# Bringing the expert rows back: joined on Pool, and turned between the steps of the norm that follows

### What is the reference?

```python
def _L0_ffn_ref(x, router_w, expert_bias, shared_w1, ..., routed_w3):
    shared_out = ...                                   # one shared expert
    scores = jax.nn.sigmoid(x @ router_w)
    _, top_idx = jax.lax.top_k(scores + expert_bias, K)        # K = 2 of 16 experts
    gates = jnp.sum(one_hot(top_idx, E) * top_scores[..., None], axis=-2)
    ...
    return shared_out + routed_out.reshape(x.shape)    # routed_out = sum over both experts

x = x + attn_a(_layernorm(x))
x = x + ffn(_layernorm(x))        # experts(0): the change
x = x + attn_b(_layernorm(x))     # norm 10 is this layernorm; attn_b samples keys at sample_idx
x = x + ffn(_layernorm(x))        # experts(1): the change, without a norm behind it
```

### What does the change do?

SyncE loads the rows so that a partition holds four neighbouring tokens of a chunk. Pool adds the second part to the first in SBUF. TensorE turns the sum with four plain transposes, in banks 6 and 7 by turns, and VectorE adds it to the stream with the tokens put back in order. Behind the first use the gate EXP_F1 is gone: TensorE turns chunk c+1 ahead of centring chunk c, and VectorE adds chunks 0 to 2 ahead of the norm and chunks 3 to 7 between the multiplications of the norm. Pool waits for the last of these additions before it goes on to its sample positions.

```diff
--- before.py
+++ after.py
@@ -461,7 +461,7 @@
 
 
 
-        SETUP, LN0, SPLIT, STAGE_A, EXP_F1, LN_B, EXP_F2 = range(7)
+        SETUP, LN0, SPLIT, STAGE_A, LN_B, EXP_F2 = range(6)
 
 
 
@@ -513,6 +513,10 @@
         def turned(n, at, slots=False, back=False):
 
             return at + (n * (2 * NC + BATCHES) + (NC if slots else NC + BATCHES if back else 0))
+
+        def joined(n, c):
+
+            return c + (n * NC + NC)
 
         def evicted(n, at):
 
@@ -645,7 +649,7 @@
                 for c in range(NC):
                     for part in range(2):
                         first = part * TOK + c * CH
-                        sp.dma_start(yback[:, c, part], back_d[first:first + CH, :].rearrange("(t p) d -> p t d", p=P))\
+                        sp.dma_start(yback[:, c, part], back_d[first:first + CH, :].rearrange("(p t) d -> p t d", p=P))\
                           .then_inc(chunk_in[c], 16)
 
             passed(sp, STAGE_A)
@@ -1154,22 +1158,31 @@
                 for i in range(BATCHES // 4):
                     four(i, i < BATCHES // 4 - 1)
 
-            def collect(n):
-
-                for c in range(NC):
-                    pe.wait_ge(chunk_in[c], 16 + 32 * (n + 1))
-                    for t in range(4):
-                        for part in range(2):
-                            last = mm(ps[:, c, t * P:(t + 1) * P], yback[:, c, part, t, :], ident[:], start=part == 0,
-                                      stop=part == 1)
-                    last.then_inc(e_t, 1)
+            def collect(n, c):
+
+                if c > 1:
+                    pe.wait_ge(e_out, nth(e_out, routed_out(n, c - 2)))
+                pe.wait_ge(add_res, nth(add_res, joined(n, c)))
+                for t in range(4):
+                    last = nc.tensor.transpose(ps[:, 6 + c % 2, t * P:(t + 1) * P], yback[:, c, 0, t, :], ident[:])
+                last.then_inc(e_t, 1)
+
+            def collected(c):
+
+                if c == 0:
+                    collect(0, 0)
+                if c < NC - 1:
+                    collect(0, c + 1)
+                pe.wait_ge(e_out, nth(e_out, routed_out(0, c)))
 
             def experts(n):
                 tokens(n)
                 prefix(n)
                 shared(n)
                 routed(n)
-                collect(n)
+                if n:
+                    for c in range(NC):
+                        collect(n, c)
 
             def choose():
                 pe.wait_ge(gathered, 1)
@@ -1345,8 +1358,7 @@
             router(9, NC - 2)()
             router(9, NC - 1)()
             experts(0)
-            gate(pe, EXP_F1)
-            norm(10, res)
+            norm(10, res, ready=collected, hooks={"apart": None})
             gate(pe, LN_B)
             pe.wait_ge(load_t, (LAYERS + 1) * 16)
             choose()
@@ -1714,7 +1726,6 @@
             act.preload_act_table_set("natural_log_exp_and_others")
             norm(9)
             experts(0)
-            gate(act, EXP_F1)
             act.preload_act_table_set("natural_log_exp_and_others")
             norm(10)
             gate(act, LN_B)
@@ -2112,10 +2123,13 @@
                 with dve.Fori(0, BATCHES // 4 - 1) as i:
                     four(i, True)
                 four(BATCHES // 4 - 1, False)
-                for c in range(NC):
-                    dve.wait_ge(e_t, nth(e_t, turned(n, c, back=True)))
-                    V.tensor_tensor(res[:, c * CH:(c + 1) * CH], ps[:, c, :], res[:, c * CH:(c + 1) * CH], ALU.add)\
-                        .then_inc(e_out, 1)
+                for c in range(NC if n else 3):
+                    add_back(n, c)
+
+            def add_back(n, c):
+                dve.wait_ge(e_t, nth(e_t, turned(n, c, back=True)))
+                o = res[:, c * CH:(c + 1) * CH].rearrange("p (q t) -> p q t", t=4)
+                V.tensor_tensor(o, ps[:, 6 + c % 2, :].rearrange("p (t q) -> p q t", t=4), o, ALU.add).then_inc(e_out, 1)
 
             def indices():
                 dve.wait_ge(load_i, 16)
@@ -2310,8 +2324,7 @@
             norm(9, xa, added=True)
             dve.wait_ge(load_g, 32)
             experts(0)
-            gate(dve, EXP_F1)
-            norm(10, xa)
+            norm(10, xa, hooks={("before", (c - 2) // 4, (c - 2) % 4): lambda c=c: add_back(0, c) for c in range(3, NC)})
             gate(dve, LN_B)
             dve.wait_ge(load_t, (LAYERS + 1) * 16)
             choose()
@@ -2446,6 +2459,9 @@
                     for b in range(4):
                         G_.indirect_dma_start(back_d, bass.IndirectOffsetOnAxis(xslot[:, g * 4 + b, D:D + 1].bitcast(I32), 0),
                                               ys[:, g % 4, b, :], None).then_inc(rows_out[g % 4], 16)
+                for c in range(NC):
+                    pool.wait_ge(chunk_in[c], 16 + 32 * (n + 1))
+                    G_.tensor_tensor(yback[:, c, 0], yback[:, c, 0], yback[:, c, 1], ALU.add).then_inc(add_res, 1)
 
             def diagonal(t, value):
                 G_.affine_select(out=t, in_=t, compare_op=ALU.not_equal, fill=value, base=0, pattern=[[-1, P]],
@@ -2497,7 +2513,7 @@
                 weight_parts(winh, winl, M("win"), l * 3 + 4, win_set)
             gate(pool, STAGE_A)
             experts(0)
-            gate(pool, EXP_F1)
+            pool.wait_ge(e_out, nth(e_out, routed_out(0, NC - 1)))
             pool.wait_ge(idx_ready, 1)
             samples = [pool.value_load(idx_c[0:1, k:k + 1], min_val=0, max_val=SEQ - 1) for k in range(SAMPLES)]
             for r in range(3):
```

### Where does the old version spend its time?

How to read it: one execution, slowest core, us unless ns; L and a number is a source line. 1 busy time by engine, 2 the same in 40 slices (tenths; PEclk the granted TensorE clock), 3 DMA queues, 4 the chain that set the end, 5 groups by cost and what they waited for, 6 DMA issues and landing times.

```text
span 2489.8 us, 48523 instructions
## 1 busy us (share of the span) xinstructions
PE 2041.4 (82%) x15147; PEld 1313.9 (53%) x15147; DVE 1652.7 (66%) x2399; ACT 1593.2 (64%) x2580; POOL 706.6 (28%) x994
## 2 busy tenths in 40 slices
PE   6968888978888996888997888896795768886794
PEld 4434446534444743444653444474584457864584
DVE  4668867667884766886766888467541477857441
ACT  6548888737888854888873788874462324464361
POOL 0123321023331012332102333105665210006574
PEclk8969999988999996999998999998897889998897
DMA  3044410033340004441003343032233010032324
GB/s 123 12 125 122 117 54 7 10 88 105 117 117 9 10 11 120 123 117 57 7 10 87 108 122 109 9 70 50 74 101 100 10 30 5 1 59 60 105 70 134
DMA packets 116965, 172.21 MB, mean 69 GB/s; under 512 B 13728, under 2 KB 75168, under 8 KB 116512
## 3 DMA queue, kind: packets, MB, share of 16 engines
q1 hardware_dynamic: 107552, 150.66, 21.8%
q0 software_dynamic: 9216, 19.02, 2.3%
HBM read 85.19 MB, written 82.35 MB: 67 GB/s over the span
## 4 chain that ended last, share of the span: by engine, by line
PE 53%; DVE 17%; POOL 12%; issue 9%; DMA 4%; ACT 2%; POOLq 1%; SPq 1%; DVEq 0%; ACTq 0%
DVE hmx L1911 11%; PE ps L875 10%; PE ps L841 9%; POOL back_scratch L2447 6%; POOL slot_scratch L2442 5%; PE ps L783 2%; DMA hqk_scratch<-hqks 2%; PE ps L733 2%; PE ps L684 2%; PE ps L1271 1%; PE ps L1248 1%; PE ps L1163 1%; PE ps L1196 1%; PE ps L720 1%; PE ps L722 1%
## 5 line engine op out<-in xcount | busy, mean ns | idle before, releaser
L1488 ACT ACTIVATE hpt<-ps 128x1024 f32<-128x1024 f32 x512 | 518.8, 1022 | 47.7 <-PE ps L862 44.7
L841 PE MATMUL ps<-hqk 24*128 24x256 f32 x2048 | 270.6, 351 | 161.0 <-DVE hmx L1911 113.5
L1911 DVE TENSOR_REDUCE hmx<-ps 128x4 f32<-128x1024 f32 x280 | 339.4, 1224 | 67.7 <-PE ps L841 60.4
L841 PEld LDWEIGHTS ps<-hqk 24*128 24x128 f32 x2048 | 163.6, 200 | 373.2 <-DVE hmx L1911 230.0
L875 PE MATMUL ps<-hpt,hvx 128*32 128x256 f32 x4096 | 285.5, 398 | 0.0
L862 PE MATMUL ps<-hqk 26*128 26x256 f32 x2048 | 266.4, 340 | 1.6 <-ACT hpt L1488 1.6
L1512 ACT ACTIVATE hrow<-ps 128x512 f32<-128x512 f32 x232 | 138.6, 597 | 123.9 <-PE ps L841 123.9
L1904 DVE TENSOR_REDUCE hmx<-ps 128x2 f32<-128x512 f32 x232 | 160.6, 692 | 70.0 <-PE ps L841 70.0
L2447 POOL DMA_INDIRECT back_scratch<-ys,xslot x160 | 153.3, 958 | 84.3 <-issue 48.1
L862 PEld LDWEIGHTS ps<-hqk 26*128 26x128 f32 x2048 | 158.6, 192 | 20.2 <-issue 12.6
L1920 DVE TENSOR_REDUCE hmx<-hrow 128x2 f32<-128x512 f32 x232 | 159.5, 687 | 11.1
(11 more groups left out here) (323 smaller groups left out, 5141.8 us busy)
## 6 DMA issues: line engine op xcount, KB each, us to landing
hqk_scratch<-hqks SPq DMA_DIRECT2D x64, 768.0 KB, 3.3
hqk<-hqk_scratch SPq DMA_DIRECT2D x256, 192.0 KB
slot_scratch<-filler SPq DMA_DIRECT2D x10, 1040.0 KB, 16.0
xslot<-slot_scratch SPq DMA_DIRECT2D x20, 520.0 KB, 4.4
yback<-back_scratch SPq DMA_DIRECT2D x32, 256.0 KB, 5.2
mw<-mw_in SPq DMA_DIRECT2D x10, 516.5 KB, 3.6
w12raw<-w_in SPq DMA_DIRECT2D x1, 2560.0 KB, 9.0
back_scratch<-ys,xslot POOLq DMA_INDIRECT x160, 2.2
```

What stands on the lines that cost most here:

```text
L841: return mm(ps[:, bank + o % 2, qt * SEQ:(qt + 1) * SEQ], hqk[r][32 * g:32 * g + 24, j, 0, qt * P:(qt + 1) * P], hqk[r][32 * g:32 * g + 24 ...
L1488: A(hpt[:, j, g:g + 2, :, :], ps[:, 2 + g:4 + g, :], ACT.Exp, scale=QSCALE).then_inc(hd_exp, 1)
L1911: V.tensor_reduce(hmx[:, r].rearrange("p t (g j) -> p g t j", j=4)[:, g:g + 2, :, j], ps[:, bank:bank + 2, :].rearrange("p x (t k) -> p x ...
```

### What were the times without the change?

| | |
|---|---|
| time, median of 3 runs | 2493.26 us (2491.81 to 2496.97) |
| the profiled execution's own time | 2491.54 us |
| its span in the profile | 2489.8 us |
| granted TensorE clock, mean | 0.923 |
| busy: PE / DVE / ACT / POOL | 82% / 66% / 64% / 28% |
| chain that ended last, by engine | PE 53%; DVE 17%; POOL 12%; issue 9%; DMA 4%; ACT 2% |

### What was expected?

The prediction took the end of VectorE's last addition, with Pool's 19.7 us of reads behind it, to set the gate LN_B. It summed +8 us there and -3.5 at the end to about 4.5 slower: 2497.8 us, range 2490.5 to 2503.

### Did it help?

Slower: a run takes 0.66% more time than it did.

The changed kernel takes 2510.42 us (median of ten runs, 2504.82 to 2512.01) against 2493.48 us of the kernel before beside it (ten runs). The ratio is 1.0066, with a 95% interval from 1.0054 to 1.0078: 13 to 19 us slower.

A forecast was written before the change was run, and what follows sets the result against it.

The forecast's parts named there:

- The norm is not what ends the stretch; Pool's reads behind the last addition are: Behind experts(0): the chain runs from VectorE's last addition into Pool's reads of the sample positions, 19.7 us that stay.
- The last addition comes 8 us later, because it stands behind the norm's fifth multiplication: On VectorE behind experts(0): the last addition of routed rows ends at about 1944.7 us, against 1936.9 before.
- The gate comes 8 us later: At LN_B behind experts(0): the gate comes 8 us later, since Pool's reads begin only after the last addition.
- The norm itself ends some 5 us sooner: Norm 10 behind experts(0): begins at about 1923, is stretched by some 7 us, yet ends some 5 us sooner.
- The end of the kernel is 3.5 us shorter, by Pool's pace of 1.28 us a chunk: Behind experts(1): Pool's additions, 10.2 us, and last transposes, about 1.0, replace 16.0 us of turning; up to 4.8 less, 3.5 taken.

### Why the kernel got slower, and why the prediction was too low

The forecast was 2497.8 us with a range of 2490.5 to 2503.0; measured were 2510.42 against 2493.48. The direction was right and so was the first half of the mechanism, but the forecast added up +8 us in the stretch behind the first expert block and -3.5 us at the end of the kernel, and the traces show +16.3 and -0.5.

The main cause is that Pool, not the norm, opens the gate behind the norm (LN_B), and that the change gave Pool a later start and a longer road. Pool reads 35 sample positions into registers, which takes 19.7 us in both kernels, and it begins when the last addition of routed rows is done. Counted from the first load of rows, that addition ended at 21.2 us before and at 31.1 after. Behind the reads Pool then drained for 6.87 us instead of 0.31. That makes 9.8 + 6.6 us, the 16.3 us by which the gate opened later, within rounding.

- **The norm is not what ends the stretch; Pool's reads behind the last addition are: right.** With the reads alone moved ahead of the wait for that addition, the changed kernel took 2496.49 us, ratio 0.9997 to the kernel before, though its last addition ended as late as in the changed kernel (30.7 us against 31.1).
- **The last addition comes 8 us later, because it stands behind the norm's fifth multiplication: right, and a little too small.** It is 9.8 us. With all chunks turned and added ahead of the norm it ended 17.4 us behind the first load instead of 31.1, and the kernel took 2501.78 us (ratio 1.0022).
- **"The gate comes 8 us later": wrong, this is the step that failed.** It counted the reads and put the rest of Pool's road to the gate at nothing. But the gate that the change removed (EXP_F1) held a drain of Pool, taken behind the indirect DMAs, and in the kernel before it was over 16 us before the last addition. Without it the first drain is that of the gate behind the reads, where the other engines wait for it. One more drain ahead of Pool's wait brought the piece from 6.87 to 0.31 us (2507.41 us, ratio 1.0051); and leaving the same drain out of the kernel before made the piece 6.87 us there (2498.05 us, ratio 1.0019, 1.0003 to 1.0036), with the gate 6.2 us later. The Trainium skill, in Perfetto Trace Analysis, section "Sequencer-only Instruction (DRAIN, etc)", puts the wait for a semaphore outside the profiled part of such an instruction. The rows agree, for this drain's length doesn't hang on when the other engines come: 6.87 us in all four kernels that take it there, begun anywhere from 4.1 us before to 11.9 us behind the norm's end.
- **The norm itself ends some 5 us sooner: wrong, without effect on the sum.** It ended 39.3 us behind the first load against 39.8. TensorE waits to centre a chunk until VectorE has added it behind a multiplication, and so three times the whole round of product, square, variance and root stood in a row. With Pool's reads and drain both off the stretch, the interleaved kernel's gate opened at 38.8 us and that of the same kernel with the chunks turned ahead at 35.0: the interleaving lost 3.8 us where it was meant to overlap. TensorE's granted clock doesn't account for it: from the first turning to the norm's end it was 0.80 in the interleaved one and 0.78 in the other, and TensorE was busy for 24.6 us against 24.0.
- **The end of the kernel is 3.5 us shorter, by Pool's pace of 1.28 us a chunk: right for the additions, wrong for the end, by the same drain.** From the first load to the last addition it took 17.4 us instead of 20.6, 3.2 less. But the span ended 5.3 us behind that addition instead of 2.6. Before, Pool's drain at the last gate was over at 2471.9, 15 us ahead of VectorE's last addition. The change gave Pool eight more additions behind its indirect DMAs, and the drain now ends 6.6 us behind the last of them, at 2502.5, where VectorE is done at 2497.8; the other engines pass the gate at 2502.5, and SyncE has waited at the last barrier since 2500.1. All six profiled kernels with Pool's row additions show this wait of about 3 us, the two without them 0.2; none of them takes the drain off the end, so what that would bring is not measured.

Two things stay open. Between LN_B and the loads of the second use the profiled execution of the changed kernel took 2.5 us more than the one before, and the five variants of it that were tried between 2.5 and 5.2 us more, in instructions that the change leaves alone; the kernel before with only Pool's drain left out took 0.1 us more there. In that stretch TensorE's same 2359 products were busy for 388.8 us before and 391.1 us after, and for 394.2 us in the variant with both of Pool's burdens gone and the interleaving kept, so much of it is slower products; why they were slower is not shown. And in that variant the gate opened 3.0 us sooner than before, while the time stayed the same (0.9987 to 1.0014). Its 5.2 us more behind the gate could be the reason; no run separates them.

### What carries over to other kernels?

Before work is spread among the steps of a stage, look for who waits for its last piece: here an engine that sat 28% busy held 19.7 us of register reads behind it, so only the end of the last addition counted, and those reads had a free place 30.5 us wide much earlier. A gate that is taken out also takes out the drain that it hid; the next gate pays for it. Work added behind an engine's indirect DMAs moves its drain in the same way: at the end of the kernel no gate was removed, and the eight new additions still put Pool's drain last. And when one chunk's addition is queued behind another chunk's last step, three engines' latencies stand in a row at each turn, so that turning and adding everything ahead was shorter (35.0 us against 38.8).

### What did the runs show of the hardware?

Pool's first drain behind a long row of indirect DMAs, with or without eight 128x512 additions between them, took 6.87 us to the hundredth in four kernels where Pool had read 35 registers since; a second one took 0.31. It is not tied to the reads: with none between the DMAs and the drain it ended 6.6 us behind Pool's last addition, and so it did at the end of the changed kernel (7.92 us, begun 1.3 us before that addition was over). In the kernel before, both of its drains behind indirect DMAs ended 6.6 us behind Pool's last DMA instruction. What Pool does in that time no run shows.

Loads of the same 4.19 MB in rows of 2 KB a partition instead of 512 B were issued in 8.25 us instead of 13.52. Between 1915 and 1935 us of the kernel before and between 1910 and 1925 us of the changed one, the DMA view (transfer rate in 40 slices) read:

```profile
GB/s 17 0 0 88 209 337 349 249 195 163 236 305 345 345 320 288 296 284 284 285 295 297 297 319 265 300 290 314 292 299 257 295 200 87 44 12 0 0 0 0
```

```profile
GB/s 0 0 0 0 104 251 371 355 355 290 268 273 273 279 290 339 328 306 350 393 393 410 328 393 426 377 426 399 371 426 399 399 415 361 404 300 131 27 0 0
```

So 512 B rows ran at some 290 GB/s in their steady part and 2 KB rows at some 400 GB/s. The Trainium skill, in DMA: Bandwidth & Descriptors, section "Specifications", gives 512 B as the least transfer for line rate; here the step from 512 B to 2 KB still brought over a third more, and the measurement decides.
